# Experts with w1 as the stationary operand, row transposes two tiles ahead, and one set of moments for two norms

### Which function is being tuned?

```python
def _layernorm(x, eps=1e-05):
    m = jnp.mean(x, axis=-1, keepdims=True)
    v = jnp.var(x, axis=-1, keepdims=True)
    return (x - m) / jnp.sqrt(v + eps)

# block
h = x + attention(layer_norm(x, ln1_w, ln1_b), w_qkv, b_qkv, w_o, b_o)      # 16 heads of 8
return h + moe_ff(layer_norm(h, ln2_w, ln2_b), w_gate, w1, b1, w2, b2)

# moe_ff: 8 experts, the two best of each token
for e in range(N_EXPERTS):
    we = jnp.sum(jnp.where(ti == e, tw, 0.0), axis=-1)
    h = jax.nn.gelu(t @ w1[e] + b1[e]) @ w2[e] + b2[e]      # 128 -> 512 -> 128
    out = out + we[:, None] * h

# whole
x = _layernorm(x + mix(x))
x = _layernorm(x + block(x))
```

### What was edited?

Three things change. In the expert stage w1 becomes the stationary operand: the up product now puts the 512 hidden features on partitions in four blocks, so that the activation needs no transposes; the bias is added in four activations of ScalarE, one per block. Since the stationary operand is read from a fixed address, VectorE copies the expert's w1 and b1 (516 columns) into one of four buffers, two tiles ahead. Row transposes also run two tiles ahead, through two banks and four buffers. In the front of attention the second norm's factor is worked out from the variance v of the first: the variance after the first norm is v/(v+eps), so the two together divide by sqrt(v(1+eps)+eps^2), and the second set of moments goes. The host puts w1 and b1 into one array, so the load of b1 goes too.

```diff
-            def go_up(n, p, col):
+            def turn_got(n, q, r):
+                pe.wait_ge(got_loaded[q % GOT], uses(r, q, GOT) * 16 + 16)
+                at_least(pe, got_t_done, n - 1)
+                pe.transpose(got_bank[q % 2][:, 0:P], got[q % GOT][:, 0:D], ident[:]).then_inc(got_turned, 1)
+
+            def go_up(n, q):
                 pe.wait_ge(got_t_done, n + 1)
-                at_least(pe, up_drained, n - 1)
-                pe.matmul(up_bank[p][:, :], got_t[p][:], w1_cols[:, bass.ds(col, HID)], start=True, stop=True).then_inc(up_filled, 1)
-
-            def turn_act(n, p):
-                pe.wait_ge(act_done, n + 1)
-                at_least(pe, act_t_done, n - 1)
-                for c in range(HC):
-                    last = pe.transpose(act_t_bank[p][:, c * P:(c + 1) * P], act[p][:, c * P:(c + 1) * P], ident[:])
-                last.then_inc(act_turned, 1)
+                pe.wait_ge(w1_ready, n + 1)
+                at_least(pe, act_done, n - 1)
+                for c in range(HC):
+                    last = pe.matmul(up_bank[q % 2][:, c * P:(c + 1) * P], w1_now[q % WCUR][:, c * P:(c + 1) * P],
+                                     got_t[q % GT], start=True, stop=True)
+                last.then_inc(up_filled, 1)
...
             def slot_of_pe(n, q, r):
                 fixed = isinstance(n, int)
+                down = not fixed or n >= 2
+                down_col = columns_of(n - 2) if down else None
+                if not fixed or n + 2 < MOE_TILES:
+                    turn_got(n + 2, q + 2, r)
                 if down:
-                    go_down(n - 3, (q + 1) % 2, down_col)
+                    go_down(n - 2, q - 2, down_col)
+                if not fixed or n < MOE_TILES:
+                    go_up(n, q)
...
# ScalarE
+            def both_inverse_stds(b):
+                a.wait_ge(aggregated[0], b + 1)
+                a.activation(log_var[:, 0, :], mean_var[:, 0, :, 1], ACT.Ln, bias=eps_col[:, 0:1])
+                a.activation(log_var[:, 1, :], mean_var[:, 0, :, 1], ACT.Ln, bias=eps_sq_col[:, 0:1], scale=1.0 + EPS).then_inc(logged[0], 1)
+                a.wait_ge(logged[0], b + 1)
+                a.activation(rstd[:, 0:2, :], log_var[:, 0:2, :], ACT.Exp, scale=-0.5).then_inc(rstd_done[0], 1)
...
-                    a.dma_start(w1_sb[:], w1.rearrange("e d h -> d e h")).then_inc(loaded_moe, 16)
+                    a.dma_start(w1_sb[:], w1_b1).then_inc(loaded_moe, 16)
...
-                    a.dma_start(b1_sb, b1.rearrange("(o e) h -> o e h", o=1).broadcast_to([P, EXPERTS, HID])).then_inc(loaded_moe, 16)
...
-                    if g == 3 and body.front:
-                        inverse_std(1, body.i + 2)
...
-                        inverse_std(0, body.i + 2)
+                        both_inverse_stds(body.i + 2)
...
-            def tile_act(n, p):
-                a.wait_ge(up_drained, n + 1)
-                at_least(a, act_turned, n - 1)
-                a.activation(act[p][:], up[p][:], ACT.Gelu_apprx_tanh).then_inc(act_done, 1)
-
-            def tile_act_t(n, p):
-                a.wait_ge(act_turned, n + 1)
+            def tile_act(n, q, r):
+                a.wait_ge(up_filled, n + 1)
                 at_least(a, down_filled, n - 1)
-                a.activation(act_t[p], act_t_bank[p][:, :], ACT.Copy).then_inc(act_t_done, 1)
+                for c in range(HC):
+                    last = a.activation(act[q % 2][:, c * P:(c + 1) * P], up_bank[q % 2][:, c * P:(c + 1) * P],
+                                        ACT.Gelu_apprx_tanh, bias=w1_now[q % WCUR][:, HID + c:HID + c + 1])
+                last.then_inc(act_done, 1)
...
# VectorE
-                    last = normalise(1, t, normed[:, t:t + 1, :], x1_all[:, bass.ds(b * TB + t, 1), :])
+                    last = normalise(1, t, normed[:, t:t + 1, :], mixed[:, t:t + 1, :])
...
-                        if body.front:
-                            aggregate(1, i + 2)
...
-                        if body.front:
-                            moments_x1(i + 2)
...
-            def bias_up(n, p):
+            def copy_w1(n, q):
                 e = v.value_load(expert_i[0:1, bass.ds(n, 1)], min_val=0, max_val=EXPERTS - 1)
-                v.wait_ge(up_filled, n + 1)
-                at_least(v, act_done, n - 1)
-                v.tensor_tensor(up[p][:].unsqueeze(1), up_bank[p][:, :].unsqueeze(1), b1_sb[:, bass.ds(e, 1), :], ALU.add).then_inc(up_drained, 1)
+                at_least(v, up_filled, n - WCUR + 1)
+                at_least(v, act_done, n - WCUR + 1)
+                v.tensor_copy(w1_now[q % WCUR].unsqueeze(1), w1_sb[:, bass.ds(e, 1), :]).then_inc(w1_ready, 1)
...
             def slot_of_v(n, q, r):
                 fixed = isinstance(n, int)
+                if not fixed or n + 2 < MOE_TILES:
+                    evacuate_got(n + 2, q + 2)
+                    copy_w1(n + 2, q + 2)
+                if not fixed or n >= 2:
+                    gate_down(n - 2, q - 2, r)
```

More of the change, by code:

```diff
@@ L54 @@
 PUT = 4
+WCUR = 4
+GT = 4
 CT = 4
@@ L167, in build @@
 def build(nc, x, x_t, w_in_t, xis, proj, ln1_w, ln1_b, ln2_w, ln2_b, w_qkv, b_qkv, w_o, b_o, w_gate,
-          w1, b1, w2, b2, out):
+          w1_b1, w2, b2, out):
     ctx = ExitStack()
@@ L182, in build @@
         eps_col = sb("eps_col", [P, 1])
+        eps_sq_col = sb("eps_sq_col", [P, 1])
         xis_col = sb("xis_col", [P, 1])
@@ L198, in build @@
         ln_cols = sb("ln_cols", [P, 4])
-        w1_sb = sb("w1_sb", [P, EXPERTS, HID])
+        w1_sb = sb("w1_sb", [P, EXPERTS, HID + HC])
         w2_sb = sb("w2_sb", [P, EXPERTS, HC, D])
@@ L213, in build @@
         xt_all = sb("xt_all", [P, TOKENS])
-        assert EXPERTS * HID == TOKENS
-        b1_sb = xt_all[:].rearrange("p (e h) -> p e h", e=EXPERTS)
         xsq = sb("xsq", [P, SEQ])
@@ L273, in build @@
         got = [got_space[:, n * ROW:(n + 1) * ROW] for n in range(GOT)]
[L274 to L277, removed]
+        got_t = [qk[:, p * P:(p + 1) * P] for p in range(GT)]
+        w1_now = [xt_all[:, p * (HID + HC):(p + 1) * (HID + HC)] for p in range(WCUR)]
+        act = [v_ext[p][:].rearrange("p t h e -> p (t h e)")[:, 0:HID] for p in range(2)]
         down = [sb(f"down{p}", [P, D]) for p in range(2)]
@@ L298, in build @@
         pv_bank, turn_bank, front_a, front_b = banks[4:8]
-        up_bank, act_t_bank, down_bank = banks[0:2], banks[2:4], banks[4:6]
-        got_bank = banks[6]
+        up_bank, down_bank = banks[0:2], banks[4:6]
+        got_bank = banks[6:8]
         loaded_features = sem("loaded_features")
@@ L361, in build @@
         got_turned, got_t_done = sem("got_turned"), sem("got_t_done")
-        up_filled, up_drained = sem("up_filled"), sem("up_drained")
+        w1_ready = sem("w1_ready")
+        up_filled = sem("up_filled")
         act_done = sem("act_done")
-        act_turned, act_t_done = sem("act_turned"), sem("act_t_done")
         down_filled, down_drained = sem("down_filled"), sem("down_drained")
@@ L838, in _ @@
             pe.wait_ge(table_ready, 1)
-            pe.wait_ge(loaded_moe, 16 * 4)
-            w1_cols = w1_sb[:].rearrange("p e h -> p (e h)")
+            pe.wait_ge(loaded_moe, 16 * 3)
             w2_cols = w2_sb[:].rearrange("p e c d -> p (e c d)")
@@ L848, in turn_got @@
                 pe.wait_ge(got_loaded[q % GOT], uses(r, q, GOT) * 16 + 16)
-                at_least(pe, got_t_done, n)
-                pe.transpose(got_bank[:, 0:P], got[q % GOT][:, 0:D], ident[:]).then_inc(got_turned, 1)
-            def go_up(n, p, col):
+                at_least(pe, got_t_done, n - 1)
+                pe.transpose(got_bank[q % 2][:, 0:P], got[q % GOT][:, 0:D], ident[:]).then_inc(got_turned, 1)
+            def go_up(n, q):
                 pe.wait_ge(got_t_done, n + 1)
-                at_least(pe, up_drained, n - 1)
-                pe.matmul(up_bank[p][:, :], got_t[p][:], w1_cols[:, bass.ds(col, HID)], start=True, stop=True).then_inc(up_filled, 1)
@@ L857, in turn_act @@
-            def turn_act(n, p):
-                pe.wait_ge(act_done, n + 1)
-                at_least(pe, act_t_done, n - 1)
-                for c in range(HC):
-                    last = pe.transpose(act_t_bank[p][:, c * P:(c + 1) * P], act[p][:, c * P:(c + 1) * P], ident[:])
-                last.then_inc(act_turned, 1)
-            def go_down(n, p, col):
-                pe.wait_ge(act_t_done, n + 1)
+                pe.wait_ge(w1_ready, n + 1)
+                at_least(pe, act_done, n - 1)
@@ L866, in go_down @@
+                for c in range(HC):
+                    last = pe.matmul(up_bank[q % 2][:, c * P:(c + 1) * P], w1_now[q % WCUR][:, c * P:(c + 1) * P],
+                                     got_t[q % GT], start=True, stop=True)
+                last.then_inc(up_filled, 1)
+            def go_down(n, q, col):
+                pe.wait_ge(act_done, n + 1)
                 at_least(pe, down_drained, n - 1)
                 for c in range(HC):
```

(81 more changed lines are left out.)

### What did one profiled run look like?

How to read it: one execution, slowest core, us unless ns; L and a number is a source line. 1 busy time by engine, 2 the same in 40 slices (tenths; PEclk the granted TensorE clock), 3 DMA queues, 4 the chain that set the end, 5 groups by cost and what they waited for, 6 DMA issues and landing times.

```text
span 635.4 us, 15297 instructions
## 1 busy us (share of the span) xinstructions
PE 515.7 (81%) x3679; PEld 371.9 (59%) x3680; DVE 427.1 (67%) x1365; ACT 365.8 (58%) x843; POOL 261.6 (41%) x386
## 2 busy tenths in 40 slices
PE   4357599999999999999999978159999999999600
PEld 2244466766676667666766645137777677777500
DVE  7436187779777877797779755626666666666465
ACT  3355377777777777777777756114444444444327
POOL 8201032455345524553455224604444445444551
PEclk9999699999999999999999989559999999999955
DMA  3286633224312432243125510211211211121094
GB/s 102 79 246 186 211 100 104 65 69 117 107 61 66 116 99 66 66 116 103 62 66 165 173 29 18 63 38 53 56 54 51 53 54 54 50 57 52 30 271 127
DMA packets 61906, 58.06 MB, mean 91 GB/s; under 512 B 7376, under 2 KB 56144, under 8 KB 61616
## 3 DMA queue, kind: packets, MB, share of 16 engines
q1 hardware_dynamic: 54384, 41.19, 24.2%
q0 software_dynamic: 4544, 9.39, 4.7%
q10 hardware_dynamic: 2944, 7.08, 3.4%
HBM read 33.04 MB, written 24.59 MB: 91 GB/s over the span
## 4 chain that ended last, share of the span: by engine, by line
PE 60%; ACT 11%; DVE 10%; DMA 6%; issue 6%; POOL 2%; DVEq 2%; ACTq 2%; SPq 1%; POOLq 0%
PE bank L855 9%; PE bank L692 9%; PE bank L868 9%; PE bank L711 8%; PE bank L725 7%; ACT probs L977 5%; PE bank L861 4%; PE bank L663 3%; DMA key_pack<-spill 2%; PE bank L700 2%; ACTq L994 2%; DVE stats L1111 2%; DVE row_max L1183 1%; DMA spill<-qk_lo 1%; PE bank L850 1%
## 5 line engine op out<-in xcount | busy, mean ns | idle before, releaser
L1183 DVE TENSOR_REDUCE row_max<-bank 128x2 f32<-128x512 f32 x256 | 170.2, 682 | 56.1 <-PE bank L692 54.7
L977 ACT ACTIVATE probs<-bank 128x512 f32<-128x512 f32 x256 | 147.3, 600 | 17.1 <-PE bank L711 12.8
L692 PE MATMUL bank<-key_pack,query_pack 96*128 96x512 f32 x256 | 112.0, 449 | 29.4 <-DMA key_pack<-spill 15.7
L711 PE MATMUL bank<-query_pack,key_pack 128*128 128x256 f32 x512 | 115.0, 311 | 13.2 <-ACT query_pack L963 9.6
L610 POOL DMA_INDIRECT result_dram<-probs,goes_to x71 | 69.2, 975 | 100.2 <-DVE probs L1394 95.5
L711 PEld LDWEIGHTS bank<-query_pack,key_pack 128*128 128x128 f32 x512 | 88.5, 191 | 30.7 <-ACT probs L977 12.4
L1045 ACT ACTIVATE act<-up 128x512 f32<-128x512 f32 x71 | 44.7, 630 | 105.3 <-DVE up L1385 105.3
L579 POOL DMA_INDIRECT sorted_dram<-rows,place_i x64 | 64.4, 1006 | 90.3 <-DVE rows L1256 75.7
L692 PEld LDWEIGHTS bank<-key_pack,query_pack 96*128 96x128 f32 x256 | 48.0, 193 | 62.8 <-DVE row_max L1183 36.7
L1385 DVE TENSOR_TENSOR up<-bank,xt_all 128x512 f32<-128x512 f32 x71 | 49.1, 691 | 50.7 <-PE bank L855 48.4
L855 PE MATMUL bank<-w_sb,got_t 128*128 x142 | 77.6, 629 | 2.5 <-DVE got_t L1379 1.9
(11 more groups left out here) (156 smaller groups left out, 820.7 us busy)
## 6 DMA issues: line engine op xcount, KB each, us to landing
spill<-qk_hi SPq DMA_DIRECT2D x32, 256.0 KB, 2.5
query_pack<-spill SPq DMA_DIRECT2D x16, 384.0 KB
key_pack<-spill SPq DMA_DIRECT2D x64, 96.0 KB
key_pack<-sorted_dram SPq DMA_DIRECT2D x71, 65.0 KB, 1.8
spill<-qk_lo SPq DMA_DIRECT2D x32, 128.0 KB, 2.0
w_sb<-w_dram ACTq DMA_DIRECT2D x1, 2048.0 KB, 9.5
xt_all<-b_dram ACTq DMA_DIRECT2D x1, 2048.0 KB, 7.3
probs<-result_dram SPq DMA_DIRECT2D x8, 256.0 KB, 4.9
```

What stands on the lines that cost most here:

```text
L692: pe.matmul(score_bank[u % 2][:, :], query_pack[body.p][0:96, g, qt * P:(qt + 1) * P], key_pack[body.p][0:96, h:h + 2, :], start=True, sto ...
L711: last = pe.matmul(exp_bank[j % 2][:, kt * SEQ:(kt + 1) * SEQ], key_pack[p][:, GH * gg + j, kt * P:(kt + 1) * P], query_pack[p][:, gg, :], ...
L977: a.activation(probs[:, GH * ((g + 1) % 2) + j, :, :], exp_bank[j % 2][:, :], ACT.Exp, scale=SCALE).then_inc(exp_done, 1)
L1183: v.reduce_max(row_max[g % 2][:, qt, 96 + 2 * pair:98 + 2 * pair], score_bank[u % 2][:, :].rearrange("p (h k) -> p h k", h=2), AX.X).then_ ...
```

### What were the times without the change?

| | before |
|---|---|
| time, median of 3 runs | 637.11 us (635.28 to 638.57) |
| time of the profiled execution | 637.19 us |
| span of the profiled execution | 635.4 us |
| busy over the span: TensorE, VectorE, ScalarE, GpSimd | 515.7, 427.1, 365.8, 261.6 us |
| busy from 120 to 360 us (attention): TensorE, VectorE, ScalarE, GpSimd | 226.2, 193.6, 180.7, 106.1 us |
| busy from 420 to 560 us (experts): TensorE, VectorE, ScalarE, GpSimd | 137.8, 87.0, 61.7, 62.2 us |
| granted TensorE clock, 120 to 360 us and 420 to 560 us | 1.00 and 0.98 |
| share of the chain that ended last: TensorE, ScalarE, VectorE, DMA | 60%, 11%, 10%, 6% |

### Faster or slower?

Change in run time: -3.6%.

The changed kernel takes 613.46 us (median of 4 runs, 611.83 to 614.33) against 636.19 us before: a ratio of 0.9642, 95% interval 0.961 to 0.9674. The profiled execution took 613.0 us with a span of 611.2 us, against 635.4 us.

The account below looks back on a forecast made before the run. The prediction took TensorE to set the pace in the expert stage, busy 137.8 of 140 us. Its terms, 637 - 25 - 6 - 1 - 1 = 604 us, gave a forecast of 605 us, range 589 to 622.

Parts of the forecast that it names:

- TensorE at 2.05 us a tile, 2.15 us with a gap: Expert stage: without the activation transposes a tile falls from 2.48 to about 2.05 us, taken as 2.15 for less register-load cover.
- VectorE under 2 us a tile: Expert stage: VectorE loses the 691 ns bias add, gets a copy estimated at 0.3 to 0.7 us, stays under 2 us.
- the expert term: Expert stage: 23 us less over 71 tiles and 2 us from a pipeline one slot shorter; 25 us in the sum.
- The strongest way to slower: Expert stage: VectorE's slot paces at about 2.65 us a tile, costing 12 us; 641 us in all; chance of slower 0.04.
- The second moments worth 0.4 us a batch, 6 us in all: Attention: dropping them takes about 0.4 us off TensorE's 0.79 us row-maximum wait per batch, some 6 us over 16 batches.
- The start, 1 us: Start of the kernel: one moments step leaves the chain, 1 us less.
- ScalarE's stall at issuing a weight load, 1 us: ScalarE's 11.43 us stall may shrink, with longer pieces in the first load and the bias load gone; 1 us less.

### Why was the prediction right in direction and too large in size?

The forecast was 605 us, 31 us less, with a range of 589 to 622 us; the kernel took 613.46 us, 22.7 us less. The main cause of the gain is the expert stage: the four activation transposes and ScalarE's eviction behind them are gone, a tile in the loop takes 2.34 instead of 2.48 us, and the stage is 16.5 us shorter: 8.6 us in the 56 looped tiles, the rest in the slots ahead of and behind the loop. The two smaller parts of the change do not bring this: the norm part alone gave 2.3 us on the kernel before, and with the row transposes only one tile ahead the changed kernel took 615.4 us. The stage would have been some 20 us shorter still had VectorE not become the pace: with one of VectorE's two register loads per tile left out (one expert's output bias then serves every tile), the kernel took 593.2 us.

- **TensorE at 2.05 us a tile, 2.15 us with a gap.** This was too dear. TensorE needs 1.90 us: that is the distance of the first eight slots, and of all slots in the run without the w1 copy (589.1 us). The 0.1 us was for eight short passes that no longer cover the register load at the start of TensorE's slot. That gap is not there: in the run without the copy the load stayed, and TensorE was busy for 100.0 of 100 us. In the changed kernel the load costs nothing either; with it left out the kernel took 613.5 us.
- **VectorE under 2 us a tile.** This is the step that failed: VectorE's slot set the pace at 2.34 us, and the expert term came out at 16.5 us where 25 were forecast. The four instructions add up to 0.40 + 0.43 + 0.29 + 0.29 = 1.41 us, and the copy's 0.43 us was inside the estimate. But two register loads stand in the same queue. VectorE is idle for 0.50 us on average ahead of the copy and for 0.37 us ahead of the bias add, and 1.41 + 0.50 + 0.37 = 2.28 us. By the terms named, the forecast counted instructions that the profile counts as busy; register loads are not among them. Before the change the loads seem to have cost little: VectorE waited 0.7 us a slot for the up product, and the load could run in that wait. No run tried this. The strongest way to slower that was named, VectorE's slot with its two register loads, is what happened, at 2.34 us instead of 2.65 us; its 2.65 us were not worked out, and its total does not add up (12 us more a stage with all other gains lost is 649 us; the 641 us named keep 8 us of them).
- **The second moments worth 0.4 us a batch, 6 us in all.** This failed. TensorE's wait for the row maximum, 0.79 us a batch, fell by 0.2 us only, and the second norm's logarithm, moved ahead of ScalarE's fourth exponential, made TensorE wait 0.24 us elsewhere: 21.18 us a batch before and after. The norm part alone on the kernel before gave 632.7 against 635.0 us. With the second factor worked out behind that exponential the new wait vanished and a batch took 20.99 us, though the whole kernel, at 613.6 us, was not measurably faster.
- **The start, 1 us.** The first projection comes 1.4 us earlier, as forecast. With the norm part alone a lead of 1.3 us there had shrunk to 0.5 us in the steady batches, so it is not shown that all of it lasts.
- **ScalarE's stall at issuing a weight load, 1 us.** It fell from 11.43 to 8.99 us; with the norm part alone, which kept the load of b1, it was 11.02 us. The lead at the first projection behind the stall was 4.6 us, of which the start and the stall explain 3.8 us; in the steady batches it was 4.3 us. Another 2.3 us came behind the last packed batch. There TensorE's wait for the packed keys, which come back from device memory, fell from 2.27 to 1.46 us, and the values product behind it took 1.07 us at a granted clock of 1.00, where before it took 1.94 us at 0.56 (nearly all at the 1.2 GHz level). Dropping the load of b1 does not explain this: with the norm part alone, which kept that load, the product was not slow there, and with the second norm's factor later, which dropped it, it was slow (1.93 us).

Luck has a part in how near the forecast came. TensorE, priced 0.25 us too dear, stood in for a VectorE that was priced too cheap, so the tile was forecast at 2.15 us and took 2.34 us; with TensorE's true 1.90 us the same reasoning would have given about 587 us, below the range. Outside the expert stage 8 us were forecast and 7.7 us came in the profiled executions, but mostly not where they were expected: the 6 us from the second moments failed, and the stall and the last packed batch brought 4.7 us.

The chain of waits hid the cause: of a round of eight tiles it gave some 70% to TensorE, and named VectorE only for the 4.7 us around the place where the loop branches. TensorE was busy for 92.5 of 100 us and VectorE for 57.6, and VectorE was the pace. The Trainium skill, in "Trainium Kernel Development and Optimization", Performance Expectations, says that matmul busy time is a bad measure of how close a kernel is to its limit and that the weight loads' busy share is a good one. The traces of the changed kernel agree: its loop ran at 1.90/2.34, or 81%, of TensorE's own pace, and the matmuls were busy for 92.5 of 100 us, the weight loads for 82.6; without the copy they were busy for 100.0 and 99.8. Which engine paces the share does not tell: before, TensorE paced with its matmuls busy for 98.6 and its weight loads for 71.2 of 100 us.

### What carries over to other kernels?

When a change takes work off the engine that paces, add up the next engine's whole slot, its queue included: register loads, waits and branches hold up later instructions though the profile does not count them as busy. A register load that costs nothing while its engine waits can become part of the pace once that wait is gone. Slots outside the loop can show what the old pacer can do: here 1.90 us against 2.34 us in the loop. They are not the looped slots, though: outside the loop VectorE's slot, too, took only 2.00 us, with 0.3 us instead of 0.5 us ahead of the copy. So the same instructions can cost more in a loop; whether the computed address of the register load makes the difference was not tried.

### What did the runs show of the hardware?

A register load of VectorE from on-chip memory showed as 0.30 and 0.19 us of its sequencer, with the gaps 0.58 us from 506.32 to 506.90 us, and leaving one out of a slot gave 0.38 us a tile. The Trainium skill, in "DMA: Bandwidth & Descriptors", Latency and other measured facts, gives a floor of about 600 ns for a tensor load. It does not say from which memory or on which engine, so whether it means this load is open; the 0.58 us are near it.

The 516-column copy took 433 ns in the changed kernel. In the run with one register load left out three copies in a row took 640, 560 and 670 ns; what lengthened them was not tried:

```profile
480.13 0.64 DVE L1353 COPY xt_all<-w_sb 128x516 f32 x1 [0.51 <-ACT v_ext L1035]
...
482.20 0.56 DVE L1353 COPY xt_all<-w_sb 128x516 f32 x1 [0.49 <-ACT v_ext L1035]
...
484.07 0.67 DVE L1353 COPY xt_all<-w_sb 128x516 f32 x1 [0.48 <-ACT v_ext L1035]
```
